# The type weights of the networks' stage: split in eight pieces by ScalarE and VectorE instead of in two instructions by GpSimd

## The chip, the cores and the metric

The kernel runs on one core of a Trainium2 chip. The metric is the device time of one execution in microseconds (us), the median of several runs.

## What is computed

The input `x` is 4 batches of 512 tokens with 256 features. Two layers follow each other; the change lies in the last stage of the second, called the networks here. For each batch it computes three networks of the form relu(x W1) W2 with 1024 hidden features: two shared ones and one whose weights are chosen by the batch's type (0 to 2). A gate, made from the first token's outputs, mixes the three. Behind that comes a layer norm, a router and two GELU networks, whose result is added to `x`.

```
s0 = _dense(x, swi[0], swo[0])
s1 = _dense(x, swi[1], swo[1])
wi_sel = wi[type_label]
wo_sel = wo[type_label]
h = jax.nn.relu(jnp.einsum('bsd,bdf->bsf', x, wi_sel))
eo = jnp.einsum('bsf,bfd->bsd', h, wo_sel)
gate_in = jnp.concatenate([eo[:, 0], s0[:, 0], s1[:, 0]], axis=-1)
w = jax.nn.softmax(jax.nn.relu(gate_in @ g1) @ g2, axis=-1)
return eo * w[:, 0] + s0 * w[:, 1] + s1 * w[:, 2]
```

## The kernel before

Every product is computed in float16 with operands split in two parts: the rounded value (`hi`) and the rest (`lo`). `products` issues three matmuls for one product: hi by hi, hi by lo, lo by hi (L2333 to L2335). Weights and activations therefore all need a split into `hi` and `lo` before TensorE can use them.

The networks' stage, `layer1_networks`, is one program per engine, written out in order, with semaphores between them. It works batch by batch. A batch `b` has 40 steps `q`: 24 steps (NR) for the three relu networks of batch `b`, 8 steps each, and 16 steps (NF) for the two GELU networks of batch `b - 1`. In a step of the first kind TensorE issues the six up-products of step `q + 2` (`relu_up`), then the six down-products of step `q` (`relu_down`), which need `h_hi` and `h_lo` of that step. ScalarE makes `h_hi` by a relu out of PSUM (L2498), VectorE makes `h_lo` behind it (L2600, the tile `c_h_lo` in the trace). Batch 0 has its 24 relu steps alone; batches 1 and 2 are a loop on every engine, batch 3 is written out, and 16 GELU steps of batch 3 end the program.

Between these steps every engine does parts of the mixing of the batch before, at the steps that a table (`MIX_AT`) gives: TensorE the gate's first product at step 0 (L2370) and its second at step 1 (L2378), ScalarE `gate_relu` (tile `gate_h`, L2506) at step 2, VectorE `gate_spread` (tile `gate_hb`, L2604) at step 2, the gate's maximum at step 3, `gate_weights` (tiles `gate_w` and `z`, L2616 and L2618) at step 4, and so on. In batch 0 VectorE also makes `c_x_lo` of the other batches (L2686) at steps 3 to 5.

The type weights of a batch, two matrices of 128 x 2048 float32 values, are loaded by SyncE into `type_stage`. SyncE's program goes: load of batch 0; then for each later batch wait for `type_done` of the batch before, load, wait until the finished output of the batch before is ready, and send it. That output is finished only at the end of the loop's pass, so the load of batch 2 stands behind the sending of batch 0's output, and the load of batch 3 behind that of batch 1. GpSimd splits them in two instructions of 4096 columns: `type_hi` by adding zero (L2758), `type_lo` by subtracting (L2760). It waits for both loads, and from batch 1 on until the third network of the batch before has been computed (`pe_out`), since the same tiles are overwritten. TensorE waits for `type_done` before the third network, at step 14 of a batch.

Of the kernel before, what the change touches and what calls it, by code (L numbers as in the profile page):

```python
# [20 lines left out]
F32 = mybir.dt.float32  # L21
# [4 lines left out]
ALU = mybir.AluOpType  # L26
# [3 lines left out]
P = 128  # L30
B, S, D = 4, 512, 256
# [43 lines left out]
class Scope:  # L75
# [13 lines left out]
    def sb(self, name, shape, dt):  # L89
        return self.ctx.enter_context(self.nc.sbuf_tensor(name, shape, dt))  # L90

    def sem(self, name):
        self.sems.append(self.nc.alloc_semaphore(name=name))
        return self.sems[-1]
# [2081 lines left out]
def layer1_networks(nc, t, scope, ps, x_all, ident, mean_w, net_hi, net_lo, net_b1, net_b2, out):  # L2176
# [3 lines left out]
    type_stage = sb("type_stage", [P, 2, DC * F], F32)  # L2180
    type_hi = sb("type_hi", [P, 2, DC * F], F16)
    type_lo = sb("type_lo", [P, 2, DC * F], F16)
    zero = sb("zero", [P, 2], F32)
    h_hi = sb("c_h_hi", [P, 4, S], F16)
    h_lo = sb("c_h_lo", [P, 4, S], F16)
    gelu = sb("gelu", [P, 2, S], F32)
# [35 lines left out]

    NR, NF = 3 * F // P, 2 * F // P
    NC = F // P

    const_in = sem("c_const_in")
    ids_in = sem("c_ids_in")
    type_in = sem("type_in")
    zero_done = sem("zero_done")
    type_hi_done = sem("type_hi_done")  # L2230
    type_done = sem("type_done")
    setup = sem("c_setup")
# [64 lines left out]
    def mixes(b):  # L2297

        return ((b - 1, MIX_AT), (b, LAST_AT)) if is_last(b) else ((b - 1, MIX_AT),)
# [7 lines left out]
    @block.sync  # L2307
    def _(sp):
        sp.dma_start(ids[:, :], t["type_ids"]).then_inc(ids_in, 16)
        for dst, name in consts:  # L2310
            sp.dma_start(dst, t[name]).then_inc(const_in, 16)

        def load_type(b):
            kind = sp.value_load(ids[0:1, bass.ds(b, 1)], min_val=0, max_val=2)
            sp.dma_start(type_stage[:, 0, :], t["type_wi"][bass.ds(kind, 1)].rearrange("o p n -> (o p) n")).then_inc(type_in, 16)
            sp.dma_start(type_stage[:, 1, :], t["type_wo"][bass.ds(kind, 1)].rearrange("o p n -> (o p) n")).then_inc(type_in, 16)

        sp.wait_ge(ids_in, 16)
        load_type(0)
        with sp.Fori(1, B) as b:  # L2320
            sp.wait_ge(type_done, b)
            load_type(b)
            sp.wait_ge(out_read, read_before(b) + 3 + DC)
            sp.dma_start(out[bass.ds(b - 1, 1)].rearrange("o p k s -> (o p) k s"), y_sb[:, :, :]).then_inc(y_free, 16)
        sp.wait_ge(out_read, read_before(B) + DC)
        sp.dma_start(out[B - 1], y_sb[:, :, :]).then_inc(y_free, 16)
        sp.wait_ge(y_free, 16 + B * 16)

    @block.tensor
    def _(pe):  # L2330
# [11 lines left out]
        def relu_up(b, q):  # L2342
            n, c = q // NC, q % NC
            if n == 2 and c == 0:
                pe.wait_ge(type_done, b + 1)
            for k in range(DC):
                w_hi, w_lo = relu_weights(n, 0, k * F + c * P)
                mm = products(ps[:, q % 4, :], w_hi, w_lo, x_hi[:, bass.ds(b, 1), k, :].rearrange("p o s -> p (o s)"),
                              x_lo[:, bass.ds(b, 1), k, :].rearrange("p o s -> p (o s)"), k == 0, k == DC - 1)
            mm.then_inc(pe_up, 1)  # L2350

        def relu_down(b, q, first=False):
            n, c = q // NC, q % NC
            pe.wait_ge(h_lo_done, b * NR + q + 1)
            if c == 0:
                if n >= 1 or not first:
                    pe.wait_ge(out_read, n if first else read_before(b) + n)
            for m in range(DC):
                w_hi, w_lo = relu_weights(n, 1, c * D + m * P)
                mm = products(ps[:, 4 + m, :], w_hi, w_lo, h_hi[:, q % 4, :], h_lo[:, q % 4, :], c == 0, c == NC - 1)  # L2360
            if c == NC - 1:
                mm.then_inc(pe_out, 1)
# [132 lines left out]
    def _(act):  # L2495
# [4 lines left out]
        def keep(b, n):  # L2500
            act.wait_ge(pe_out, b * 3 + n + 1)
            act.activation(net_out[:, n, :, :], ps[:, 4:6, :], ACT.Copy).then_inc(out_read, 1)
# [42 lines left out]
        def x_high(b):  # L2545
            act.activation(x_hi[:, b, :, :], x_all[:, b, :, :], ACT.Copy).then_inc(x_hi_done, 1)

        x_high(0)
        act.activation(b2_hi[:, :], net_b2[:, :], ACT.Copy).then_inc(b2_hi_done, 1)
        for q in range(NR):  # L2550
            relu(0, q)
            if 2 <= q < 2 + B - 1:
                x_high(q - 1)
            if q in (9, 17):
                keep(0, q // NC - 1)
        keep(0, 2)
        def batch(b):
            for q in range(NR + NF):
                if q < NR:
                    relu(b, q)  # L2560
                else:
                    gelus(b - 1, q - NR)
                    if q > NR:
                        high_part(b - 1, q - NR - 1)
                if q in (9, 17, 25):
                    keep(b, q // NC - 1)
                for of, at in mixes(b):
                    if q == at["relu"]:
                        gate_relu(of)
                    if q == at["exps"]:  # L2570
                        gate_exps(of)
                    if q == at["high"]:
                        z_high(of)
                    if q == at["squares"]:
                        squares(of)
                    if q == at["root"]:
                        root(of)
                    if q == at["router_exps"]:
                        router_exps(of)
                    if q == at["p_high"]:  # L2580
                        p_high(of)
                    if q == at["keep_p"] and q < NR:
                        keep_p(of)
            high_part(b - 1, NF - 1)
# [12 lines left out]
    def _(dve):  # L2597
# [75 lines left out]
        def low_part(b, q):  # L2673
            dve.wait_ge(f_hi_done, b * NF + q + 1)
            dve.tensor_tensor(h_lo[:, q % 4, :], h_f[:, q % 3, :], h_hi[:, q % 4, :], ALU.subtract).then_inc(f_lo_done, 1)  # L2675
# [8 lines left out]
        def x_low(b):  # L2684
            dve.wait_ge(x_hi_done, b + 1)
            dve.tensor_tensor(x_lo[:, b, :, :], x_all[:, b, :, :], x_hi[:, b, :, :], ALU.subtract).then_inc(x_lo_done, 1)  # L2686

        x_low(0)

        dve.wait_ge(const_in, ALL_CONSTS)  # L2690
# [8 lines left out]
        for q in range(NR):  # L2699
            relu_low(0, q)  # L2700
            if 3 <= q < 3 + B - 1:
                x_low(q - 2)
        def batch(b):
            for q in range(NR + NF):
                if q < NR:
                    relu_low(b, q)
                else:
                    if q == NR:
                        dve.wait_ge(pb_done, b)
                    weigh(b - 1, q - NR)  # L2710
                    if q > NR:
                        low_part(b - 1, q - NR - 1)
                for of, at in mixes(b):
                    if q == at["wide"]:
                        gate_spread(of)
                    if q == at["maximum"]:
                        gate_maximum(of)
                    if q == at["weights"]:
                        gate_weights(of)
                    if q == at["add0"]:  # L2720
                        add_network(of, 0)
                    if q == at["add1"]:
                        add_network(of, 1)
                    if q == at["low"]:
                        z_low(of)
                    if q == at["centre"]:
                        centre(of)
                    if q == at["variance"]:
                        variance(of)
                    if q == at["router"]:  # L2730
                        logits(of)
                    if q == at["shares"]:
                        shares(of)
                    if q == at["p_split"]:
                        p_split(of)
            low_part(b - 1, NF - 1)
            output(b - 1)
# [11 lines left out]

    @block.gpsimd  # L2750
    def _(pool):
        pool.memset(zero[:, :], 0.0).then_inc(zero_done, 1)
        pool.memset(y_sb[:, :, :], 0.0).then_inc(y_free, 16)
        pool.wait_ge(zero_done, 1)

        def split_type(b):
            pool.wait_ge(type_in, b * 32 + 32)
            pool.tensor_tensor(type_hi[:, :, :], type_stage[:, :, :], zero[:, :, None].to_broadcast([P, 2, DC * F]), ALU.add).then_inc(type_hi_done, 1)  # L2758
            pool.wait_ge(type_hi_done, b + 1)
            pool.tensor_tensor(type_lo[:, :, :], type_stage[:, :, :], type_hi[:, :, :], ALU.subtract).then_inc(type_done, 1)  # L2760

        split_type(0)
        with pool.Fori(1, B) as b:
            pool.wait_ge(pe_out, b * 3)
            split_type(b)


def program(nc, t, out):
# [207 lines left out]
```

## Time and profile before

| | |
|---|---|
| median of 3 runs | 1723.89 us (1719.85 to 1725.32) |
| profiled execution | 1719.7 us, its span 1717.9 us |
| TensorE busy | 1427.8 us (83% of the span) |
| VectorE busy | 1005.5 us (59%) |
| ScalarE busy | 782.1 us (46%) |
| GpSimd busy | 530.1 us (31%) |

The profile shows one execution. Times in it are counted from the span's start. The networks' stage is its last part, from about 1193 us on: batch 0 until about 1272, batch 1 until about 1396, batch 2 until about 1523, then batch 3 and the tail. In rows of the trace, PE is TensorE's products, DVE VectorE, ACT ScalarE, POOL GpSimd and SPq SyncE's queue. Busy time of a product overlaps with that of the next one.

### The profile page before, as it was taken

Reading aid. Unit: us, or ns where it says so; the run is one execution under the profiler, and the core shown is the slowest. Engines: PE = TensorE matmul, PEld = TensorE weight load, DVE = VectorE, ACT = ScalarE, POOL = GpSimd, SP = SyncE. Lnnn points to the kernel's source line nnn. Section 1 sums busy time; section 2 is a strip of 40 time slices with the busy share of each in tenths; the row PEclk is TensorE's granted clock in tenths of the full one; section 3 lists DMA queues with packets and bytes.
Section 4 is the critical chain, followed back from the end, with each engine's and each line's share of the span. In section 5 each row is a group of like instructions: output and inputs, shape, how many; then the busy total and the mean of one; then the engine's idle time right before and its main releaser. Section 6 shows DMA issues by size and latency. Waiting matters only on the chain. (4 is left out here: it accounts for less than half of the span.)

```text
span 1717.9 us, 22662 instructions
## 1 busy us (share of the span) xinstructions
PE 1427.8 (83%) x7732; PEld 710.1 (41%) x7732; DVE 1005.5 (59%) x1630; ACT 782.1 (46%) x1110; POOL 530.1 (31%) x530
## 2 busy tenths in 40 slices
PE   5987888879767889998377778774899998998988
PEld 1333324334233455664244444431345444444443
DVE  3756766666437689998856655642533354354444
ACT  2824724626425897887133333331223432433453
POOL 1310801604406642221289999100330021020000
PEclk8989998989778999999589999997989998998989
DMA  7990020000005531113141212202100010010000
GB/s 244 284 74 1 25 89 1 24 0 13 13 0 153 167 96 48 56 50 117 56 127 40 66 43 46 51 11 76 69 1 1 0 61 0 0 61 1 1 13 13
DMA packets 84431, 94.06 MB, mean 55 GB/s; under 512 B 33334, under 2 KB 67783, under 8 KB 82807
## 3 DMA queue, kind: packets, MB, share of 16 engines
q1 hardware_dynamic: 75942, 75.70, 17.5%
q0 software_dynamic: 5328, 15.62, 2.7%
q10 hardware_dynamic: 3072, 1.58, 0.4%
q8 instruction: 53, 0.87, 0.2%
q14 instruction: 36, 0.29, 0.1%
HBM read 57.06 MB, written 29.45 MB: 50 GB/s over the span
## 5 line engine op out<-in xcount | busy, mean ns | idle before, releaser
L1400 DVE TENSOR_SCALAR_CACHE_REDUCE below<-mag_w,trial 128x2048 bf16<-128x2048 f32 x62 | 145.3, 2344 | 1.6 <-DVE trial L1392 0.2
L1933 ACT ACTIVATE l_prob<-ps 128x1280 f32<-128x1280 f32 x64 | 79.2, 1237 | 140.0 <-PE ps L1822 137.5
L2034 DVE TENSOR_REDUCE l_mx<-ps 128x1 f32<-128x128 f32 (+3 forms) x256 | 110.6, 484 | 51.8 <-PE ps L1800 51.8
L1323 ACT ACTIVATE rows<-mag_w,trial 128x2048 bf16<-128x2048 f32 x62 | 124.4, 2006 | 33.9 <-DVE trial L1392 31.5
L2600 DVE SCALAR_TENSOR_TENSOR c_h_lo<-ps,c_h_hi 128x512 f16<-128x512 f32 x96 | 65.4, 689 | 126.9 <-ACT c_h_hi L2498 126.9
L2498 ACT ACTIVATE c_h_hi<-ps 128x512 f16<-128x512 f32 x96 | 57.0, 596 | 174.2 <-PE ps L2335 174.2
L2333 PE MATMUL ps<-c_h_hi,net_hi 128*128 128x512 f16 x256 | 102.0, 399 | 32.1 <-DVE c_h_lo L2600 27.7
L878 POOL TENSOR_TENSOR prob<-prob,causal 128x256 f32<-128x256 f32 x64 | 52.1, 815 | 224.1 <-DVE prob L722 222.5
L2758 POOL TENSOR_TENSOR type_hi<-type_stage,zero 128x4096 f16<-128x4096 f32 x4 | 28.7, 7178 | 294.8 <-DMA type_stage<-in_type_wo 244.4
L2334 PE MATMUL ps<-c_h_lo,net_hi 128*128 128x512 f16 x256 | 101.7, 397 | 0.0
L2335 PE MATMUL ps<-c_h_hi,net_lo 128*128 128x512 f16 x256 | 101.5, 396 | 0.0
L2671 DVE TENSOR_TENSOR c_h_f<-gelu,p_b 128x512 f32<-128x512 f32 x64 | 44.2, 692 | 89.6 <-ACT gelu L2539 89.5
L1821 PE MATMUL ps<-l_q_st,l_k_st 128*128 128x512 f16 (+3 forms) x256 | 59.4, 312 | 34.0 <-DVE l_q_st L2082 32.6
L1799 PE MATMUL ps<-l_k_st,l_q_st 128*128 128x128 f16 (+3 forms) x256 | 66.8, 315 | 22.1 <-DVE l_mx L2034 15.6
L1543 POOL DMA_INDIRECT routed_out<-y_row,y_at x39 | 38.3, 983 | 144.1 <-ACT y_row L1307 143.8
L2539 ACT ACTIVATE gelu<-ps,net_b 128x512 f32<-128x512 f32 x64 | 43.8, 687 | 84.7 <-PE ps L2335 84.7
L584 ACT ACTIVATE prob<-ps 128x1280 f32<-128x1280 f32 x64 | 79.4, 1240 | 6.1 <-PE ps L384 5.4
L722 DVE TENSOR_SCALAR prob<-prob 128x1280 f32<-128x1280 f32 x64 | 60.5, 945 | 10.5 <-ACT prob L584 10.2
L710 DVE SCALAR_TENSOR_TENSOR q_st<-q_hi,signs,ps 128x512 f16<-128x512 f16 x64 | 47.4, 740 | 31.5 <-ACT q_hi L569 30.8
L1532 POOL TENSOR_TENSOR w_lo<-w_first,w_hi 128x512 f16<-128x512 f32 x48 | 55.9, 1195 | 15.6 <-ACT w_hi L1278 15.5
L1144 PE MATMUL ps<-w_hi,x_turn 128*128 x156 | 59.6, 382 | 0.5 <-POOL w_lo L1532 0.3
L1146 PE MATMUL ps<-w_lo,x_turn 128*128 x156 | 59.8, 383 | 0.0
(429 smaller groups left out, 3824.7 us busy)
## 6 DMA issues: line engine op xcount, KB each, us to landing
slots<-rows SPq DMA_DIRECT2D x1, 17280.0 KB, 68.9
w_first<-in_experts SPq DMA_DIRECT2D x48, 256.0 KB, 3.3
x_row<-slots SPq DMA_DIRECT2D x39, 128.5 KB
w_hi<-routed_out SPq DMA_DIRECT2D x8, 512.0 KB, 8.1
l_spread<-rec_d SPq DMA_DIRECT2D x16, 256.0 KB, 5.3
type_stage<-in_type_wi SPq DMA_DIRECT2D x4, 1024.0 KB, 4.9
type_stage<-in_type_wo SPq DMA_DIRECT2D x4, 1024.0 KB, 7.0
prob<-in_l_up SPq DMA_DIRECT2D x1, 2304.0 KB, 8.5
```

Of the source, the lines that this page charges most:

```text
L584: act.activation(prob[:, h % PSLOT, :], sc_ps[:, 0:SCW], ACT.Exp, scale=L0_SCALE).then_inc(exp_done, 1)
L722: dve.tensor_scalar(prob[:, h % PSLOT, :], prob[:, h % PSLOT, :], high, low, ALU.min, ALU.max).then_inc(clipped, 1)
L1146: mm = pe.matmul(o, x_turn[:, i % 2, k * P:k * P + P], lo, start=False, stop=(k == DC - 1))
L1323: act.activation(marks, mag[2][:, :], ACT.Sign, bias=trial[:, 2 + i:3 + i].bitcast(F32), scale=-1.0, accum_out=count[:, 2 + i:3 + i]).then ...
L1400: dve.tensor_scalar(below[:, :], values[:, :], limit, 0.0, ALU.is_lt, ALU.add, accum_out=into).then_inc(counted, 1)
L1799: pe.matmul(o[:, 0:n], q_st[:, p % STACKS, qt * P:qt * P + P], k_st[:, p % STACKS, a, 0:n], start=True, stop=False)
L1933: act.activation(prob[:, h % SLOTS, :], sc_ps[:, 0:SCW], ACT.Exp, scale=HD ** -0.5).then_inc(exp_done, 1)
L2034: dve.tensor_reduce(mx[:, p % 2, qt, a:a + 1], ps[:, tile % 3, 0:qt * P + P], AX, ALU.max).then_inc(row_max, 1)
L2333: pe.matmul(o, w_hi, v_hi, start=start, stop=False)
L2334: pe.matmul(o, w_hi, v_lo, start=False, stop=False)
L2335: return pe.matmul(o, w_lo, v_hi, start=False, stop=stop)
L2600: dve.scalar_tensor_tensor(h_lo[:, q % 4, :], ps[:, q % 4, :], 0.0, h_hi[:, q % 4, :], ALU.max, ALU.subtract).then_inc(h_lo_done, 1)
```

## The change

GpSimd no longer splits the type weights. They are cut in eight pieces of 128x512, four of each matrix. ScalarE writes `type_hi` of a piece by a copy (`type_high`), VectorE writes `type_lo` of it one step later (`type_low`). In batch 0 the pieces go to steps 6 to 13 of ScalarE; in the others to the steps in `PIECE_AT`. The wait for the loads and the wait for `pe_out` move from GpSimd to ScalarE. `type_done` now counts pieces: TensorE waits for four of them before the third network's first up-product, and for all eight before its first down-product; SyncE waits for all eight before it loads again.

```
+    PIECE_AT = (1, 2, 3, 8, 10, 11, 12, 13)
+    PIECES = len(PIECE_AT)
...
-            sp.wait_ge(type_done, b)
+            sp.wait_ge(type_done, b * PIECES)
...
             if n == 2 and c == 0:
-                pe.wait_ge(type_done, b + 1)
+                pe.wait_ge(type_done, b * PIECES + PIECES // 2)
...
             pe.wait_ge(h_lo_done, b * NR + q + 1)
+            if n == 2 and c == 0:
+                pe.wait_ge(type_done, (b + 1) * PIECES)
...
+        def type_high(b, i):
+
+            act.wait_ge(type_in, b * 32 + 32)
+            if i == 0 and not (type(b) is int and b == 0):
+                act.wait_ge(pe_out, b * 3)
+            matrix, at = i // (PIECES // 2), slice(i % (PIECES // 2) * S, i % (PIECES // 2) * S + S)
+            act.activation(type_hi[:, matrix, at], type_stage[:, matrix, at], ACT.Copy).then_inc(type_hi_done, 1)
...
+            if 6 <= q < 6 + PIECES:
+                type_high(0, q - 6)
...
+                if q in PIECE_AT:
+                    type_high(b, PIECE_AT.index(q))
                 for of, at in mixes(b):
...
+        def type_low(b, i):
+
+            dve.wait_ge(type_hi_done, b * PIECES + i + 1)
+            matrix, at = i // (PIECES // 2), slice(i % (PIECES // 2) * S, i % (PIECES // 2) * S + S)
+            dve.tensor_tensor(type_lo[:, matrix, at], type_stage[:, matrix, at], type_hi[:, matrix, at], ALU.subtract).then_inc(type_done, 1)
...
+                if q - 1 in PIECE_AT:
+                    type_low(b, PIECE_AT.index(q - 1))
                 for of, at in mixes(b):
...
-        def split_type(b):
-            pool.wait_ge(type_in, b * 32 + 32)
-            pool.tensor_tensor(type_hi[:, :, :], type_stage[:, :, :], zero[:, :, None].to_broadcast([P, 2, DC * F]), ALU.add).then_inc(type_hi_done, 1)
-            pool.wait_ge(type_hi_done, b + 1)
-            pool.tensor_tensor(type_lo[:, :, :], type_stage[:, :, :], type_hi[:, :, :], ALU.subtract).then_inc(type_done, 1)
-
-        split_type(0)
-        with pool.Fori(1, B) as b:
-            pool.wait_ge(pe_out, b * 3)
-            split_type(b)
```

Two places show how the order moves. The first is ScalarE at the start of the loop over batches, steps 0 to 3. `c_h_hi` is the relu of a step, `gate_h` the gate's relu of step 2. Before:

```order
L2498 ACT_TABLE_LOAD
L2498 ACTIVATE c_h_hi<-ps 128x512
L2497 REGISTER_ALU
L2498 ACTIVATE c_h_hi<-ps 128x512
L2497 REGISTER_ALU
L2498 ACTIVATE c_h_hi<-ps 128x512
L2506 ACTIVATE gate_h<-ps 128x2
L2497 REGISTER_ALU
L2498 ACTIVATE c_h_hi<-ps 128x512
```

Now:

```order
L2500 ACTIVATE c_h_hi<-ps 128x512
L2552 ISA
L2554 REGISTER_ALU
L2556 ACTIVATE type_hi<-type_stage 128x512
L2499 REGISTER_ALU
L2500 ACTIVATE c_h_hi<-ps 128x512
L2556 ACTIVATE type_hi<-type_stage 128x512
L2508 ACTIVATE gate_h<-ps 128x2
L2499 REGISTER_ALU
L2500 ACTIVATE c_h_hi<-ps 128x512
L2556 ACTIVATE type_hi<-type_stage 128x512
```

The first piece, which holds the wait for the loads (L2552 and L2554 count the semaphores' values), stands between the relus of step 1 and step 2, the second between the relu of step 2 and `gate_h`, the third behind the relu of step 3.

The second place is VectorE in the same loop, steps 2 and 3. `c_h_lo` is the low part of a step, `gate_hb` the spread gate, `gate_s` its maximum. Before:

```order
L2600 SCALAR_TENSOR_TENSOR c_h_lo<-ps,c_h_hi 128x512
L2604 COPY gate_hb<-gate_h 128x256
L2599 REGISTER_ALU
L2600 SCALAR_TENSOR_TENSOR c_h_lo<-ps,c_h_hi 128x512
L2608 TENSOR_REDUCE gate_s<-ps 128x1
```

Now:

```order
L2614 SCALAR_TENSOR_TENSOR c_h_lo<-ps,c_h_hi 128x512
L2704 ISA
L2706 TENSOR_TENSOR type_lo<-type_stage,type_hi 128x512
L2618 COPY gate_hb<-gate_h 128x256
L2613 REGISTER_ALU
L2614 SCALAR_TENSOR_TENSOR c_h_lo<-ps,c_h_hi 128x512
L2704 REGISTER_ALU
L2706 TENSOR_TENSOR type_lo<-type_stage,type_hi 128x512
L2622 TENSOR_REDUCE gate_s<-ps 128x1
```

A `type_lo` stands between `c_h_lo` and the gate's own work in each of these steps.

## Rows read from the trace of the kernel before

**Rows 1.** Waits of TensorE in the networks' stage: total us, times, longest.
```profile
PE ps L2333 <- DVE c_h_lo L2600: 27.7, 7, 9.4
```

**Rows 2.** Timeline of GpSimd: start, us, engine, line, instruction, [idle before <-releaser].
```profile
1205.42 7.68 POOL L2758 TENSOR_TENSOR type_hi<-type_stage,zero 128x4096 f16<-128x4096 f32 x1 [11.78 <-DMA type_stage<-in_type_wo]
...
1407.59 7.01 POOL L2758 TENSOR_TENSOR type_hi<-type_stage,zero 128x4096 f16<-128x4096 f32 x1 [120.19 <-DMA type_stage<-in_type_wo]
1414.68 7.92 POOL L2760 TENSOR_TENSOR type_lo<-type_stage,type_hi 128x4096 f16<-128x4096 f32 x1
...
1535.05 7.01 POOL L2758 TENSOR_TENSOR type_hi<-type_stage,zero 128x4096 f16<-128x4096 f32 x1 [112.44 <-DMA type_stage<-in_type_wo]
```

**Rows 3.** Timeline of VectorE in batches 0, 1 and 2.
```profile
1205.01 1.21 DVE L2686 TENSOR_TENSOR c_x_lo<-x_all,c_x_hi 128x1024 f16<-128x1024 f32 x1
...
1207.60 6.58 DVE L2686 TENSOR_TENSOR c_x_lo<-x_all,c_x_hi 128x1024 f16<-128x1024 f32 x1
1214.10 0.68 DVE L2600 SCALAR_TENSOR_TENSOR c_h_lo<-ps,c_h_hi 128x512 f16<-128x512 f32 x1
1214.70 8.35 DVE L2686 TENSOR_TENSOR c_x_lo<-x_all,c_x_hi 128x1024 f16<-128x1024 f32 x1
...
1282.71 4.84 DVE L2604 COPY gate_hb<-gate_h 128x256 f32<-128x256 f32 x1 [5.62 <-ACT gate_h L2506]
...
1408.13 6.50 DVE L2616 TENSOR_SCALAR gate_w<-gate_e,gate_s 128x3 f32<-128x3 f32 x1
1414.67 8.49 DVE L2618 TENSOR_SCALAR z<-net_out,gate_w 128x1024 f32<-128x1024 f32 x1
```

**Rows 4.** Timeline of TensorE: the first product behind the stall of batch 0.
```profile
1223.71 0.61 PE L2333 MATMUL ps<-c_h_hi,net_hi 128*128 128x512 f16 x1 [6.11 <-DVE c_h_lo L2600]
```

**Rows 5.** TensorE by stretch: us, busy (instructions), granted clock, DMA share, GB/s.
```profile
1213.90:1223.70 9.80, 2.96 (x13) 0.95 0.00 0
1223.70:1229.60 5.90, 5.89 (x15) 0.51 0.96 355
1404.85:1414.30 9.45, 9.45 (x47) 1.00 0.18 75
1414.30:1423.80 9.50, 0.13 (x1) 0.65 0.00 0
1423.80:1427.60 3.80, 3.79 (x10) 0.52 0.00 0
...
1542.70:1551.30 8.60, 0.21 (x2) 0.75 0.00 0
1551.30:1557.20 5.90, 5.90 (x14) 0.50 0.00 0
1276.00:1287.50 11.50, 11.47 (x42) 0.56 0.00 0
```

**Rows 6.** Timeline of SyncE's queue: the second load of batches 2 and 3.
```profile
1400.40 0.38 SPq L2316 DMA_DIRECT2D type_stage<-in_type_wo  x1
...
1527.01 0.38 SPq L2316 DMA_DIRECT2D type_stage<-in_type_wo  x1
```

**Rows 7.** Timeline of ScalarE around the start of batch 2.
```profile
1385.73 0.62 ACT L2543 ACTIVATE c_h_hi<-c_h_f 128x512 f16<-128x512 f32 x1
...
1398.09 0.60 ACT L2498 ACTIVATE c_h_hi<-ps 128x512 f16<-128x512 f32 x1 [1.99 <-PE ps L2335]
1402.43 0.17 ACT L2506 ACTIVATE gate_h<-ps 128x2 f32<-128x2 f32 x1 [3.74 <-PE ps L2370]
```

**Rows 8.** Timeline of VectorE around the start of batch 2.
```profile
1386.47 0.69 DVE L2675 TENSOR_TENSOR c_h_lo<-c_h_f,c_h_hi 128x512 f16<-128x512 f32 x1
...
1402.64 0.29 DVE L2604 COPY gate_hb<-gate_h 128x256 f32<-128x256 f32 x1 [3.22 <-ACT gate_h L2506]
```

**Rows 9.** Timeline of TensorE: the gate's second product in batches 2 and 3.
```profile
1404.85 0.50 PE L2378 MATMUL ps<-g,gate_hb 128*128 128x3 f32 x4
...
1533.29 0.52 PE L2378 MATMUL ps<-g,gate_hb 128*128 128x3 f32 x4
```

More of the change, by code:

```diff
@@ L2182, in layer1_networks @@
     type_lo = sb("type_lo", [P, 2, DC * F], F16)
-    zero = sb("zero", [P, 2], F32)
     h_hi = sb("c_h_hi", [P, 4, S], F16)
@@ L2228, in layer1_networks @@
     type_in = sem("type_in")
-    zero_done = sem("zero_done")
     type_hi_done = sem("type_hi_done")
@@ L2702, in _ @@
                 x_low(q - 2)
+            if 7 <= q < 7 + PIECES:
+                type_low(0, q - 7)
         def batch(b):
@@ L2751, in _ @@
     def _(pool):
-        pool.memset(zero[:, :], 0.0).then_inc(zero_done, 1)
         pool.memset(y_sb[:, :, :], 0.0).then_inc(y_free, 16)
-        pool.wait_ge(zero_done, 1)
-        def split_type(b):
-            pool.wait_ge(type_in, b * 32 + 32)
-            pool.tensor_tensor(type_hi[:, :, :], type_stage[:, :, :], zero[:, :, None].to_broadcast([P, 2, DC * F]), ALU.add).then_inc(type_hi_done, 1)
-            pool.wait_ge(type_hi_done, b + 1)
-            pool.tensor_tensor(type_lo[:, :, :], type_stage[:, :, :], type_hi[:, :, :], ALU.subtract).then_inc(type_done, 1)
-        split_type(0)
-        with pool.Fori(1, B) as b:
-            pool.wait_ge(pe_out, b * 3)
-            split_type(b)
 def program(nc, t, out):
```

## The prediction

> **What bounds the kernel now.** The change touches only the last of the kernel's stages, the networks, which run from about 1193 us to the end. I read the views in this order. First the waits of TensorE in that stage: its largest is for `c_h_lo` of VectorE, 27.7 us in 7 waits, the longest 9.4 us [rows 1]. So TensorE sets the pace of the stage, and where it stands still it mostly stands for VectorE. Next GpSimd's own row by row: each of its 4096-column instructions takes 7.0 to 7.9 us [rows 2]. Then VectorE over the same stretches. A `c_x_lo` takes 1.21 us while GpSimd is idle, but 6.58 us and 8.35 us when it begins inside one of GpSimd's two instructions; a `gate_w` of 128x3 elements takes 6.50 us and ends where GpSimd's first instruction ends (1407.59 + 7.01 = 1414.60 against 1408.13 + 6.50 = 1414.63); the `z` behind it takes 8.49 us and ends 0.5 us behind the second [rows 2, 3]. A `c_h_lo`, which reads PSUM, took 0.68 us in the middle of this [rows 3]. So VectorE's instructions on SBUF alone do not run beside GpSimd's; they wait for its instruction to end. Everything queued behind them waits too, and TensorE's next product waits for the next `c_h_lo`: 6.11 us in batch 0 [rows 4], 9.4 us the longest.
>
> The price in TensorE's time comes from the windows [rows 5]. At full clock 42 products of 512 columns and four tiny ones take 9.45 us: some 0.216 us a product, 2.59 us for a step (six products up, six down).
> Batch 0: of 9.80 us, 12 products are work (2.59), 7.2 lost; then 5.9 us at granted clock 0.51, the 1.2 GHz level, where half is lost: 2.9. Sum 10.1.
> Batch 2: 9.50 us with 0.13 busy, 9.4 lost; then 3.8 us at 0.52, 1.8 lost. Sum 11.2.
> Batch 3: 8.60 us with 0.21 busy, 8.4 lost; then 5.9 us at 0.50, 2.95 lost. Sum 11.35.
> Batch 1: there the lock hits a `gate_hb` (4.84 us where 0.29 is usual [rows 3, 8]), but TensorE has work at the low clock until then; by the start of its next product I put its loss at 0.2.
> Together GpSimd's split costs 10.1 + 0.2 + 11.2 + 11.35 = 32.9 us now.
>
> **What is removed.** All eight GpSimd instructions, so all of those 32.9 us: no other GpSimd work is left in the stage but one memset at its start.
>
> **What is added, as work.** Per batch eight copies on ScalarE and eight subtractions on VectorE, each 128x512. The stage already holds both forms: 0.62 us for `c_h_hi` from SBUF [rows 7], 0.69 us for `c_h_lo` from SBUF [rows 8]. That is 8 x 0.62 = 5.0 us and 8 x 0.69 = 5.5 us a batch, spread one to a step. A step is 2.59 us long for TensorE; ScalarE was idle 1.99 us of it [rows 7], VectorE's `c_h_lo` fills 0.7. Steps 2 to 4 and 9 hold the gate's and the centring's work as well; the fullest is step 9 on VectorE, 0.69 + 0.69 and two subtractions of 0.69 that wait for a product anyway. The relu of a step starts two products' groups ahead of the step that needs it: 5.2 us, of which relu and `c_h_lo` take 1.3, so some 3.9 us of delay go unseen. I cost this work at nothing; TensorE's steps cover it. Were the cover gone altogether it would be 4 x 5.5 = 22 us.
>
> **What is added, as a wait.** Batch 0 takes its pieces from step 6 on, and they lie in SBUF by 1205.42, when GpSimd started [rows 2]: no wait. The load for batch 1 is now issued after the last piece of batch 0, later than before, but has the rest of batch 0 to land. In batches 2 and 3 it is otherwise. SyncE issues their loads only behind the output of two batches earlier, at 1400.40 and 1527.01 [rows 6], in the first step of the batch. They landed when GpSimd started, at 1407.59 and 1535.05 [rows 2]: 7.2 and 8.0 us later. GpSimd could wait for that with nothing behind it. Now ScalarE waits for it at step 1, and the relu of step 2 stands behind, which ran at 1398.09 [rows 7], and behind that the second piece and `gate_h`. On VectorE the first `type_lo` stands ahead of `gate_hb`. TensorE's gate product needs `gate_hb` and ran at 1404.85 and 1533.29 [rows 9]; all later products are queued behind it.
> From the landing the chain is 0.62 (`type_hi`) + 0.60 (relu [rows 7]) + 0.69 (`c_h_lo`) + 0.69 (`type_lo`) + 0.29 (`gate_hb` [rows 8]) = 2.89 us; `gate_h`, 0.17 us behind the second piece [rows 7], is done earlier. So the gate product moves to 1410.5, 5.6 us late, and to 1537.9, 4.65 us late: 10.3 us.
> An idle stretch of this length is not in the trace before a row of steady products. After 9.5 us it cost 1.8 us of low clock, after 8.6 us 2.95 us [rows 5]; the lower bound is nothing. Upper bound: in batch 1 the clock stood at 0.56 for 11.5 us around the gate's products, 5.1 us lost [rows 5]. The new stretches are nearest the first two: I take 2.4 each, 4.8.
> New loss: 10.3 + 4.8 = 15.1 us.
>
> The landing is the one number that carries the wait, and a page disagrees with it. The trace has 7.2 and 8.0 us from the second issue [rows 2, 6]. The Trainium skill, "SBUF — State Buffer", section "SBUF: two separate sides", gives DMA some 436 GB/s into SBUF; for two megabytes that is an estimate of 4.8 us, by which both waits would be 2.4 and 3.2 us shorter and the whole 5.6 us faster than my sum. I keep the measured landing.
>
> **Sum.** 32.9 - 15.1 = 17.8 us gained. The profiled execution took 1719.7 us (span 1717.9), so 1701.9. It lies 4.2 us under the median of the runs, 1723.89, and at their lowest; from the median the sum is 1706.1. I forecast 1704.
>
> **Rivals.** (1) *The new waits cost no clock.* TensorE resumes at once at 2.4 GHz: gain 22.6, 1697 to 1701. For it: the new idle stretches are shorter than any of those that ended in low clock here; against: 6.11 us did [rows 4, 5]. The Trainium skill, "TensorE: Matmul & The Clock Gate", section "Part 1: The HAM clock gate", says that the gate looks at activity on its own schedule, not from the kernel's start, so one gap may fall either way; the trace agrees in that the longer gap here had the shorter slow stretch [rows 5]. Chance 0.18.
> (2) *The clock stays down long*, as in batch 1, 5.1 us each: gain 32.9 - 10.3 - 10.2 = 12.4, 1707 to 1711.5. For it: the gate's many tiny products are right ahead of the new stretches, as there. Chance 0.17.
> (3) *The new wait is the size of the old one*: what batches 2 and 3 gain they give back, through a chain longer than 2.89 us (a step 3 that slips too, since the pieces at steps 2 and 3 queue behind). Only batch 0 stays: gain 10.3, 1709.5 to 1713.5. Chance 0.1.
> (4) *The wait is absorbed*, because the loads land by the time the relu of step 2 is due: gain 32.9, 1687 to 1691. Against it: 1398.09 is 9.5 us before the landing. Chance 0.05.
> (5) *Slower.* The loads land so late that ScalarE's wait eats everything. Each later microsecond of landing costs one in each of two batches, so break-even is 17.8 / 2 = 8.9 us later than measured, and 0.3% slower 11.5 us: 16 to 20 us for two megabytes. Then 1725 and more. Nothing else is in flight but one output, so 0.02.
> (6) *The lock isn't GpSimd's*: VectorE stalls for another reason, nothing is gained, and the time is 1720 to 1724. The ends of the stalls fall together with GpSimd's too well [rows 2, 3]: 0.03.
> My forecast, between (1) and (2): 0.45.
>
> **Numbers.** The forecast's own range is 1699 to 1709. For 8 in 10 I add (1) and (2) and part of (3), with the 4 us that the runs differ by: 1694 to 1713. 0.3%, 5 us, is about what can be told from no change here. Faster by more than that: all but (5), (6) and 0.02 for what I have not seen, 0.93; same 0.05; slower 0.02.
>
> **What would show it.** Right: no VectorE instruction of the stage over 2 us; in batch 0 no wait of TensorE for `c_h_lo` over 1 us; in batches 2 and 3 one idle stretch of TensorE each, 4 to 6 us, that ends at the gate product and not at a `c_h_lo`, with ScalarE's first `type_hi` waiting for the DMA; a short stretch at the low clock behind it. Wrong: TensorE idle at other steps (work not covered), a second stall behind the gate product, or no stall at all in batches 2 and 3.

## The result and the profile after

The changed kernel takes 1699.85 us (median of 4 runs, 1695.14 to 1708.86) against 1721.87 us for the kernel before: a ratio of 0.9869, 95% interval 0.9832 to 0.9905. It is faster by 1.3%, inside the range and 4 us under the forecast of 1704. Its profiled execution took 1695.54 us, with a span of 1693.3 us.

What TensorE waits for in the networks' stage (the view of the waits: total us, times, longest) has changed its name. The 27.7 us for `c_h_lo` [rows 1] are down to 3.1, and the gate's second product now waits for `gate_hb`. Of the 3.1 us, 2.5 are one wait just ahead of the gate's first product of batch 1 that the kernel before has as well (2.54 us at 1276.03, the same in every kernel of this study), so it is not GpSimd's:

```profile
PE ps L2380 <- DVE gate_hb L2618: 9.4, 2, 5.0
...
PE ps L2333 <- DVE c_h_lo L2614: 3.1, 3, 2.5
```

VectorE's timeline in batch 0 answers to [rows 3]. The `c_x_lo` that took 6.58 and 8.35 us take 1.22, and the new `type_lo` 0.68; no VectorE instruction of the stage takes over 1.28 us:

```profile
1203.69 1.22 DVE L2700 TENSOR_TENSOR c_x_lo<-x_all,c_x_hi 128x1024 f16<-128x1024 f32 x1
...
1206.28 1.22 DVE L2700 TENSOR_TENSOR c_x_lo<-x_all,c_x_hi 128x1024 f16<-128x1024 f32 x1
...
1211.46 0.68 DVE L2706 TENSOR_TENSOR type_lo<-type_stage,type_hi 128x512 f16<-128x512 f32 x1
```

Batch 2 shows the new wait from its start to its end. First SyncE's second load, then ScalarE, which stands 11.25 us for it with the relu of step 2 behind, then VectorE, then TensorE:

```profile
1386.20 0.38 SPq L2316 DMA_DIRECT2D type_stage<-in_type_wo  x1
```
```profile
1393.17 0.63 ACT L2556 ACTIVATE type_hi<-type_stage 128x512 f16<-128x512 f32 x1 [11.25 <-DMA type_stage<-in_type_wo]
1393.71 0.58 ACT L2500 ACTIVATE c_h_hi<-ps 128x512 f16<-128x512 f32 x1
1394.18 0.62 ACT L2556 ACTIVATE type_hi<-type_stage 128x512 f16<-128x512 f32 x1
1394.70 0.16 ACT L2508 ACTIVATE gate_h<-ps 128x2 f32<-128x2 f32 x1
```
```profile
1394.32 0.69 DVE L2614 SCALAR_TENSOR_TENSOR c_h_lo<-ps,c_h_hi 128x512 f16<-128x512 f32 x1 [9.68 <-ACT c_h_hi L2500]
1394.93 0.68 DVE L2706 TENSOR_TENSOR type_lo<-type_stage,type_hi 128x512 f16<-128x512 f32 x1
1395.53 0.29 DVE L2618 COPY gate_hb<-gate_h 128x256 f32<-128x256 f32 x1
```
```profile
1395.87 1.02 PE L2380 MATMUL ps<-g,gate_hb 128*128 128x3 f32 x4 [5.04 <-DVE gate_hb L2618]
...
1517.91 1.02 PE L2380 MATMUL ps<-g,gate_hb 128*128 128x3 f32 x4 [4.38 <-DVE gate_hb L2618]
```

The load landed 6.97 us behind its issue (8.11 in batch 3, where ScalarE's first piece began at 1515.22), and from there to the gate's product it is 2.70 us (2.69 in batch 3). TensorE's windows (us, busy, granted clock) give the price behind it, as [rows 5] did for the old stalls: 3.4 us and 4.1 us at the 1.2 GHz level.

```profile
1390.70:1395.90 5.20, 0.16 (x2) 0.73 0.31 131
1396.70:1400.10 3.40, 3.40 (x10) 0.52 0.00 0
1513.40:1517.90 4.50, 0.13 (x1) 0.79 0.05 20
1518.80:1522.90 4.10, 4.10 (x11) 0.51 0.00 0
```

To compare kernels without the stages ahead, I cut the networks' stage at TensorE's first gate product of each batch (24 products of 128x1): first ScalarE instruction of the stage to the gate of batch 1, gate to gate, and gate of batch 3 to the span's end. Batch 0 thus lies in the first segment (to gate 1), and the stalls of batches 1, 2 and 3 in the three that follow. Each entry is a difference of two starts in the timeline, in us.

| kernel | stage's start | to gate 1 | to gate 2 | to gate 3 | to the end | stage |
|---|---|---|---|---|---|---|
| before | 1192.67 | 84.69 | 122.30 | 126.77 | 191.47 | 525.23 |
| changed | 1188.76 | 74.61 | 122.11 | 121.01 | 186.81 | 504.54 |
| gain | | 10.08 | 0.19 | 5.76 | 4.66 | 20.69 |

The remaining 3.9 us of the span's difference lie ahead of the stage, where both kernels are the same. Over the ten profiles of this study that start lies between 1188.20 and 1195.00 without any relation to what is changed behind it.

### The profile page after: what moved, and what is told of

It reads as the page before. It is cut to its first block and busy times, and to the rows that moved or that the text cites. A ratio compares the mean times of both kernels' runs of the same rounds, so it can differ in the third digit from the quotient of the medians.

```text
span 1693.3 us, 22723 instructions
## 1 busy us (share of the span) xinstructions
PE 1414.8 (84%) x7732; PEld 706.4 (42%) x7732; DVE 984.8 (58%) x1662; ACT 797.8 (47%) x1142; POOL 469.4 (28%) x521
## 5 line engine op out<-in xcount | busy, mean ns | idle before, releaser
L1144 PE MATMUL ps<-w_hi,x_turn 128*128 x156 | 59.7, 382 | 0.3 <-issue 0.2
L1145 PE MATMUL ps<-w_hi,x_turn 128*128 x156 | 59.8, 383 | 0.0
```

What stands on the lines that cost most here:

```text
L1145: pe.matmul(o, x_turn[:, i % 2, D + k * P:D + k * P + P], hi, start=False, stop=False)
```

## The experiments

In what follows, the lock is short for VectorE's instruction standing until GpSimd's ends. Experiments 1 to 4 were timed in one series, in which the kernel before took 1726.11 us, and 5 to 8 in another, in which it took 1719.30; each ratio is to the kernel before of its own series.

**1. GpSimd, but in eight pieces.** Is it GpSimd that costs, or the length of its instructions?

```
+            for i in range(PIECES):
+                matrix, at = i // (PIECES // 2), slice(i % (PIECES // 2) * S, i % (PIECES // 2) * S + S)
-            pool.tensor_tensor(type_hi[:, :, :], type_stage[:, :, :], zero[:, :, None].to_broadcast([P, 2, DC * F]), ALU.add).then_inc(type_hi_done, 1)
+                pool.tensor_tensor(type_hi[:, matrix, at], type_stage[:, matrix, at], zero[:, 0:1].to_broadcast([P, S]), ALU.add).then_inc(type_hi_done, 1)
...
-            pool.tensor_tensor(type_lo[:, :, :], type_stage[:, :, :], type_hi[:, :, :], ALU.subtract).then_inc(type_done, 1)
+                pool.tensor_tensor(type_lo[:, matrix, at], type_stage[:, matrix, at], type_hi[:, matrix, at], ALU.subtract).then_inc(type_done, 1)
```

> The kernel before, but GpSimd splits in eight pieces of 512 columns (sixteen instructions of about 0.9 us, the same total of some 60 us). Theory (the lock lasts one GpSimd instruction): no VectorE instruction waits over 1 to 2 us, TensorE's slack of 3.9 us hides that, and as ScalarE does not wait for the loads the losses of 32.9 us shrink to under 6: 25 to 33 us faster than before, so faster than the changed kernel too. Rival (what costs is GpSimd's time itself, or that it is late): within 5 us of before.

Measured: 1689.14 us against 1726.11, ratio 0.9785 (0.9750 to 0.9819): some 37 us faster than before, 4 us over the upper end of the expectation, and faster than the changed kernel, whose ratio was 0.9869 (0.9832 to 0.9905). GpSimd's time did not shrink; a piece takes 1.04 us for `type_hi` and 1.16 for `type_lo`, and up to 2.02 where it meets VectorE. VectorE's `c_x_lo` in batch 0:

```profile
1207.35 1.22 DVE L2687 TENSOR_TENSOR c_x_lo<-x_all,c_x_hi 128x1024 f16<-128x1024 f32 x1
...
1209.93 1.84 DVE L2687 TENSOR_TENSOR c_x_lo<-x_all,c_x_hi 128x1024 f16<-128x1024 f32 x1
```

One of them waits 0.6 us, not 5 or 7. The timeline of GpSimd in the same stretch shows that the waiting goes both ways, 1.04 against 2.02 for pieces of the same size:

```profile
1210.65 2.02 POOL L2761 TENSOR_TENSOR type_hi<-type_stage,zero 128x512 f16<-128x512 f32 x1
...
1216.96 1.04 POOL L2761 TENSOR_TENSOR type_hi<-type_stage,zero 128x512 f16<-128x512 f32 x1
```

So GpSimd's work was never the cost; that VectorE had to wait for the end of a 7 to 8 us instruction was.

**2. The changed kernel with early loads.** SyncE's loop is written out so that a load stands behind the pieces of the batch before alone.

```
-        with sp.Fori(1, B) as b:
-            sp.wait_ge(type_done, b * PIECES)
-            load_type(b)
-            sp.wait_ge(out_read, read_before(b) + 3 + DC)
-            sp.dma_start(out[bass.ds(b - 1, 1)].rearrange("o p k s -> (o p) k s"), y_sb[:, :, :]).then_inc(y_free, 16)
+        sp.wait_ge(type_done, PIECES)
+        load_type(1)
+        for b in range(2, B + 1):
+            if b < B:
+                sp.wait_ge(type_done, b * PIECES)
+                load_type(b)
+            sp.wait_ge(out_read, read_before(b - 1) + 3 + DC)
+            sp.dma_start(out[b - 2], y_sb[:, :, :]).then_inc(y_free, 16)
```

> The changed kernel, with the loads of batches 2 and 3 issued ahead of the outputs that they stood behind. Theory (the new stalls are ScalarE's wait for the load and nothing else): TensorE no longer waits for gate_hb, some 14 us faster than the changed kernel, 30 to 36 faster than before. Rival (the pieces' work is not covered): the stalls shrink, but 4 us or more a batch stay, less than 8 us faster than the changed kernel.

Measured: 1687.28 us, ratio to before 0.9770 (0.9739 to 0.9800): 39 us faster, 3 us over the upper end of the expectation, and not to be told from experiment 1, as the intervals overlap. Its load of batch 2 is issued at 1316.20, some 70 us before it is needed; ScalarE's first piece of the batch follows the relu of step 1 at once and the relu of step 2 stands 1.57 us ahead of the gate's first product, as in the kernel before:

```profile
1385.47 0.60 ACT L2503 ACTIVATE c_h_hi<-ps 128x512 f16<-128x512 f32 x1 [1.19 <-PE ps L2338]
1385.96 0.62 ACT L2559 ACTIVATE type_hi<-type_stage 128x512 f16<-128x512 f32 x1
1388.06 0.60 ACT L2503 ACTIVATE c_h_hi<-ps 128x512 f16<-128x512 f32 x1 [1.48 <-PE ps L2338]
```

TensorE's wait for `gate_hb` is gone. The stage took 491.30 us, 13.2 us less than in the changed kernel, and 491.30 us in experiment 1 as well: with the lock gone in one way or the other, and no new wait, nothing of the split is left on TensorE's path: its waits of 0.8 us and more in the stage are the same seven in both, of the same lengths within 0.1 us. The work of the pieces is covered.

**3. The changed kernel with its first pieces later.**

```
-    PIECE_AT = (1, 2, 3, 8, 10, 11, 12, 13)
+    PIECE_AT = (5, 6, 7, 8, 10, 11, 12, 13)
```

> The changed kernel, with the first three pieces at steps 5, 6 and 7 in place of 1, 2 and 3; the loads as they are. Theory: the loads land before step 5, no wait, 12 to 15 us faster than the changed kernel, although VectorE's steps 6 and 7 (0.69 + 0.69 + 1.27) are as long as TensorE's. Rival (work not covered): what the wait gives back is lost in those steps, less than 6 us faster.

Measured: 1688.14 us, ratio 0.9788 (0.9755 to 0.9820); the stage took 491.5 us, and TensorE's wait for `gate_hb` is gone here too. The wait can be avoided by an earlier load or by a later use.

**4. The kernel before with early loads.** The same edit of SyncE's loop in the kernel before, with `type_done` counting batches: does the late load explain the old loss?

> The kernel before (GpSimd, two long instructions), with the early loads alone. GpSimd then starts when the third network of the batch before is done, in the GELU steps, where VectorE's instructions are all on SBUF. Theory (the lock): the stall moves there, 7 to 15 us in each of batches 2 and 3, so between 5 us faster and 8 us slower than before. Rival (before lost its time because the load, and so the split, was late): 15 us or more faster than before.

Measured: 1735.54 us against 1726.11, ratio 1.0061 (1.0038 to 1.0084): 9.4 us slower by the medians, 1.4 us more than I had expected at most, and the rival is out. GpSimd starts earlier, in the GELU steps, and VectorE's timeline there shows the lock on other instructions. GpSimd, then VectorE:

```profile
1349.47 7.45 POOL L2761 TENSOR_TENSOR type_hi<-type_stage,zero 128x4096 f16<-128x4096 f32 x1 [65.17 <-PE ps L2338]
1357.00 8.26 POOL L2763 TENSOR_TENSOR type_lo<-type_stage,type_hi 128x4096 f16<-128x4096 f32 x1
```

```profile
1348.76 0.69 DVE L2674 TENSOR_TENSOR c_h_f<-gelu,p_b 128x512 f32<-128x512 f32 x1 [1.90 <-ACT gelu L2542]
...
1351.34 6.12 DVE L2674 TENSOR_TENSOR c_h_f<-gelu,p_b 128x512 f32<-128x512 f32 x1 [1.29 <-ACT gelu L2542]
1357.39 8.41 DVE L2678 TENSOR_TENSOR c_h_lo<-c_h_f,c_h_hi 128x512 f16<-128x512 f32 x1
```

Behind them TensorE stands 11.4 us, twice, and then runs at the low clock; its windows for the first of the two:

```profile
1354.40:1365.80 11.40, 0.06 (x1) 0.66 0.00 0
1365.80:1371.80 6.00, 5.94 (x15) 0.51 0.00 0
```

**5. The lock alone.** The early-load kernel with two GpSimd instructions in batch 0 whose result nobody uses. SyncE alone waits for them, before it loads batch 1.

```
+        unused = p_b[:, :, :, :].rearrange("p a b s -> p (a b s)").bitcast(F16)
+        pool.wait_ge(type_in, 32)
+        for i in range(2):
+            pool.tensor_tensor(unused, type_stage[:, :, :].rearrange("p m n -> p (m n)"), type_stage[:, :, :].rearrange("p m n -> p (m n)"), ALU.subtract).then_inc(extra, 1)
+            pool.wait_ge(extra, i + 1)
```

> The early-load kernel with two GpSimd instructions of 4096 columns added in batch 0, started by the same loads as in the kernel before, that read the stage and write a tile which nothing uses yet; the outputs are the same. No engine waits for them, SyncE alone does, much later. Theory (the lock): batch 0 gets its stall back, 9 to 11 us from the stage's start to the gate's first product of batch 1, and the rest stays; 8 to 12 us slower than early load. Rival (TensorE lost its time to work that needed GpSimd's result): no change, within 2 us of early load.

Measured: 1695.55 us against 1719.30, ratio 0.9864 (0.9820 to 0.9907), where early load had 0.9770. The first segment of the stage went from 74.67 to 83.76 us: 9.1 us of batch 0 are back, with no computing engine waiting for GpSimd's result. In the same series it is 11.7 us slower than experiment 6, which has no such stall. GpSimd and then VectorE in that stretch:

```profile
1202.52 15.60 POOL L2785 TENSOR_TENSOR p_b<-type_stage 128x4096 f16<-128x4096 f32 x2 [11.85 <-DMA type_stage<-in_type_wo]
```
```profile
1204.67 6.58 DVE L2705 TENSOR_TENSOR c_x_lo<-x_all,c_x_hi 128x1024 f16<-128x1024 f32 x1
1211.77 7.43 DVE L2705 TENSOR_TENSOR c_x_lo<-x_all,c_x_hi 128x1024 f16<-128x1024 f32 x1
```

**6. The same, but GpSimd only writes.**

```
-            pool.tensor_tensor(unused, type_stage[:, :, :].rearrange("p m n -> p (m n)"), type_stage[:, :, :].rearrange("p m n -> p (m n)"), ALU.subtract).then_inc(extra, 1)
+            pool.memset(unused, 0).then_inc(extra, 1)
```

Here `unused` is `p_b` seen as 8192 bytes a partition.

> The same, but the two GpSimd instructions only write (memsets of 8192 bytes a partition into the unused tile). What batch 0 blocks is VectorE's c_x_lo, a subtraction with both operands in SBUF. Theory A (the lock is over reads; the Trainium skill, SBUF - State Buffer, Who interferes with whom, says that an instruction with two SBUF operands contends only with a GpSimd instruction that reads): as fast as early load, within 2 us, c_x_lo at 1.2 us. Theory B (any long GpSimd instruction on SBUF locks it out): a stall as long as the memsets, 4 to 12 us slower.

Measured: 1683.83 us against 1719.30, ratio 0.9789 (0.9750 to 0.9827), where early load had 0.9770 in the other series: the intervals overlap. The first segment is 74.81 us, early load's 74.67. The two memsets fill 13.91 us, as long as the reading pair within 2 us, and a `c_x_lo` that begins inside them takes its usual time:

```profile
1202.55 13.91 POOL L2785 MEMSET p_b<- 128x8192 uint8 x2 [13.34 <-DMA type_stage<-in_type_wo]
```
```profile
1203.20 1.22 DVE L2705 TENSOR_TENSOR c_x_lo<-x_all,c_x_hi 128x1024 f16<-128x1024 f32 x1
1205.79 1.22 DVE L2705 TENSOR_TENSOR c_x_lo<-x_all,c_x_hi 128x1024 f16<-128x1024 f32 x1
```

So it is GpSimd's reading that blocks a subtraction of two SBUF operands, as far as a memset can stand for an instruction that only writes. The Trainium skill, "SBUF — State Buffer", section "Who interferes with whom", says that a VectorE instruction with two SBUF inputs contends with a GpSimd instruction that reads SBUF and not with one that only writes it; the trace agrees, with 6.58 us against 1.22. Whether `gate_w` and `gate_hb`, with one operand in SBUF, would pass a writing GpSimd wasn't tried.

**7 and 8. Four and two pieces.** Experiment 1 with pieces of 1024 and of 2048 columns.

> GpSimd splits in four pieces of 1024 columns (eight instructions of about 2 us). Theory (the lock lasts one instruction, and some 3.9 us of delay go unseen): single waits of VectorE up to 2 us, hidden, except where several blocked instructions follow each other (gate_w, z and two additions): 0 to 6 us slower than the eight pieces. Rival (any splitting frees it, or only the total counts): equal to the eight pieces, or to the kernel before.

> GpSimd splits in two pieces of 2048 columns (four instructions of 3.5 to 4 us). Theory: a wait of VectorE is up to 4 us, about what goes unseen, and two in a row are not: 6 to 20 us slower than the eight pieces, still 15 us or more faster than before. Rival (the total counts): like the kernel before.

Measured: 1689.12 us, ratio 0.9824 (0.9780 to 0.9869), for four, and 1705.49 us, ratio 0.9918 (0.9886 to 0.9951), for two, both against 1719.30. Two pieces are 13.8 us faster than before, where I had expected 15 or more. The stage took 491.28 and 507.18 us, against 491.30 with eight pieces. With instructions of 1.9 to 2.9 us nothing is lost; with 3.6 to 4.9 us batch 0 still loses nothing (first segment 74.84 us), but batches 2 and 3 lose 7.0 and 8.9 us against experiment 1. VectorE in batch 2 with two pieces shows why: four blocked instructions come behind each other, two of them with nothing between, and only a `c_h_lo` slips between the others.

```profile
1396.70 2.97 DVE L2617 TENSOR_SCALAR gate_w<-gate_e,gate_s 128x3 f32<-128x3 f32 x1
1399.71 4.63 DVE L2619 TENSOR_SCALAR z<-net_out,gate_w 128x1024 f32<-128x1024 f32 x1
1404.26 0.68 DVE L2601 SCALAR_TENSOR_TENSOR c_h_lo<-ps,c_h_hi 128x512 f16<-128x512 f32 x1
1404.87 4.01 DVE L2623 SCALAR_TENSOR_TENSOR z<-net_out,gate_w,z 128x1024 f32<-128x1024 f32 x1
1408.80 0.68 DVE L2601 SCALAR_TENSOR_TENSOR c_h_lo<-ps,c_h_hi 128x512 f16<-128x512 f32 x1
1409.40 4.48 DVE L2623 SCALAR_TENSOR_TENSOR z<-net_out,gate_w,z 128x1024 f32<-128x1024 f32 x1
```

The 3.9 us of slack that the prediction worked out agree with both. In batch 0 VectorE's longest waits are 1.95 and 3.27 us (a `c_x_lo` of 3.17 and one of 4.49 us, with a `c_h_lo` between) and are not seen; in batch 2 `gate_w` and `z` together wait 6.6 us before the next `c_h_lo`, and that is. All the kernels' segments in one table:

| kernel | to gate 1 | to gate 2 | to gate 3 | to the end | stage |
|---|---|---|---|---|---|
| 1, GpSimd in eight | 74.63 | 122.09 | 113.73 | 180.85 | 491.30 |
| 2, early load | 74.67 | 122.06 | 113.72 | 180.85 | 491.30 |
| 3, later pieces | 74.86 | 121.85 | 117.06 | 177.73 | 491.50 |
| 4, before, early load | 84.44 | 133.90 | 133.11 | 183.84 | 535.29 |
| 5, lock alone | 83.76 | 117.58 | 115.41 | 182.31 | 499.06 |
| 6, write alone | 74.81 | 121.90 | 113.73 | 178.09 | 488.53 |
| 7, GpSimd in four | 74.82 | 121.89 | 113.73 | 180.84 | 491.28 |
| 8, GpSimd in two | 74.84 | 121.87 | 120.71 | 189.76 | 507.18 |

## Why the prediction was right

- **What bounds, and the lock.** Right, and shown by doing it: the same GpSimd work in short instructions costs nothing (1, 7), long instructions that no computing engine waits for cost batch 0's loss again (5). One sentence went too far: not all of VectorE's instructions on SBUF alone wait. A reciprocal of 128x1 began 0.35 us behind the start of GpSimd's `type_hi` [rows 2], in the kernel before, and took its usual time:

```profile
1407.94 0.15 DVE L2614 RECIPROCAL gate_s<-gate_s 128x1 f32<-128x1 f32 x1
```

- **The price of the old stalls.** Batch 0: 10.1 forecast, 10.08 measured against the changed kernel, which has no stall there. Batch 1: 0.2 against 0.19. Batches 2 and 3 measure against early load: 126.77 - 113.72 = 13.05 where I had 11.2, and 191.47 - 180.85 = 10.6 where I had 11.35. Batch 2 was mis-sized by 1.85: I counted one stretch at the low clock behind the stall and overlooked a second one, behind the router's small products. The window of the kernel before shows it, 10 us at 0.83, 1.7 us lost; the changed kernel has 1.00 there. Whether the stall brought that stretch is not shown: experiment 3, which has no stall in this segment, lost 3.3 us to the clock in it.

```profile
1440.00:1450.00 10.00, 10.00 (x56) 0.83 0.00 0
```

  That batch 3 fits so well is in part luck of the yardstick. From gate 3 to the end early load ran at a lower granted clock than experiment 6, whose program there is the same; against experiment 6 batch 3's old loss is 191.47 - 178.09 = 13.4 us. Early load, then experiment 6:

```profile
1503.40:1684.20 180.80, 168.57 (x797) 0.95 0.02 7
```
```profile
1498.70:1676.80 178.10, 165.30 (x797) 0.97 0.02 7
```

- **The new work costs nothing.** Right: the stage is as long with the pieces on ScalarE and VectorE (2) as with them on GpSimd (1).
- **The new wait.** Right in place and chain. Landing 7.2 and 8.0 us forecast, 6.97 and 8.11 measured; from there 2.89 forecast, 2.70 and 2.69 measured, since consecutive instructions overlap by 0.1 us; idle 5.04 and 4.38 us where I had 5.6 and 4.65. The estimate of 4.8 us, from the rate in the Trainium skill, "SBUF — State Buffer", section "SBUF: two separate sides", is out as a time of landing, since it counts the transfer alone. The rate itself is near what the kernel before shows in batch 2: between the issue at 1400.40 and the landing at 1407.59 the DMA engines moved 401 and 442 GB/s in two stretches and about 100 in the two around them.

```profile
1400.00:1402.00 2.00, 1.00 0.54 107
1402.00:1404.00 2.00, 1.00 0.96 401
1404.00:1406.00 2.00, 1.00 1.05 442
1406.00:1408.00 2.00, 1.00 0.24 98
```

- **Its clock.** I took 2.4 us each, between rivals (1) and (2). Half of 3.4 and of 4.1 us is 1.7 and 2.05, and the gate's four tiny products together took 1.02 us where they took 0.50 [rows 9], 0.5 us more in each batch: 2.2 and 2.6. Both rivals are out for this execution by the windows. By the time alone rival (1) would not be: 1699.85 lies in its 1697 to 1701. Against early load the new loss is 121.01 - 113.72 = 7.3 us in batch 2, where I had 8.0, and 186.81 - 180.85 = 6.0 in batch 3, where I had 7.05. Against experiment 6 the second is 8.7 us: it hangs on the same yardstick as the old loss.
- **The other rivals.** (3) and (4) are out by the same rows, (5) by the landing, (6) by experiment 5.
- **The sum.** 17.8 forecast, 20.7 measured in the stage. Old loss less new loss needs no yardstick, as it is the gain in the first table: 10.1 forecast and 10.08 measured for batch 0, 0.2 and 0.19 for batch 1, 3.2 and 5.76 for batch 2, 4.3 and 4.66 for batch 3. So the term that was off is batch 2's, by 2.6 of the 2.9 us: 1.85 are the second stretch at the low clock, 0.7 the new loss that was smaller. By my sum the profiled execution would have taken 1701.9, and it took 1695.5; 3.9 us of that lie ahead of the stage, in the kernel's scatter. Against early load's stage the old split cost 33.9 us (525.23 - 491.30), of which the change gave back 13.2 through its new wait.

## What to carry to other kernels

When an instruction of a few elements takes microseconds and ends with another engine's, look at what the other engine is doing with the shared memory, and shorten its instruction before moving its work: here the same work in pieces of 1024 columns gained as much as a better version of the move. When work moves to an engine that others wait for, its waits move too: ask what stands behind the wait on the new engine, and issue the load earlier or use it later. Slack can be measured in advance (5.2 us less 1.3 here) and tells how long a piece may be, but it holds for one wait, not for several in a row.

## What the runs showed of the hardware

The same products took TensorE a different time in different executions. From gate 1 to gate 2 the lock-alone kernel took 117.58 us and early load 122.06, with the same instructions; TensorE was busy throughout, at 0.97 and 0.93 of its clock. The windows of the lock-alone kernel, of early load (this segment and the next) and of experiment 3 (gate 2 to gate 3):

```profile
1273.50:1391.00 117.50, 117.20 (x555) 0.97 0.06 22
```
```profile
1267.60:1389.60 122.00, 121.70 (x555) 0.93 0.06 22
1389.60:1503.40 113.80, 113.58 (x557) 1.00 0.06 23
```
```profile
1384.90:1502.00 117.10, 116.88 (x556) 0.97 0.06 22
```

Busy time multiplied by the granted clock is the same in all four, 113.2 to 113.7 us. So a difference of 4 us between two profiles of such a kernel can be the clock's, and segments have to be compared with the clock beside them.
